# Elu drained from PSUM by ScalarE, and norms without affine applied by ScalarE, in a four-block graph attention kernel

**Profile.** The page is one execution under the profiler, slowest core; times in us unless marked ns, Lnnn a source line. Parts: engine busy times, 40 slices in busy tenths (PEclk is TensorE's granted clock), DMA queues, the critical chain, the costliest instruction groups (busy, mean ns, idle before and its releaser), DMA issues. The chain is left out here.

```text
span 3917.7 us, 45428 instructions
## 1 busy us (share of the span) xinstructions
PE 3561.7 (91%) x15414; PEld 2511.2 (64%) x15604; DVE 2628.6 (67%) x8159; ACT 1343.9 (34%) x2337; POOL 288.1 (7%) x214
## 2 busy tenths in 40 slices
PE   4899999997889999998788999999888899999986
PEld 2666666665656666666565666666665666666665
DVE  3766665687576666667758666667866866666776
ACT  2433333233533333323453333332344333332243
POOL 0000000100000001010000000011000000001000
PEclk9999999999999999999999999999999999999998
DMA  4100000011100000010110000001010000000000
GB/s 126 43 1 1 22 1 33 2 64 34 43 1 1 2 21 14 20 33 33 43 33 1 1 22 1 33 1 63 3 54 22 1 1 22 1 22 1 1 1 22
DMA packets 48774, 82.26 MB, mean 21 GB/s; under 512 B 5504, under 2 KB 36640, under 8 KB 48544
## 3 DMA queue, kind: packets, MB, share of 16 engines
q1 hardware_dynamic: 48544, 79.35, 6.2%
HBM read 70.96 MB, written 8.39 MB: 20 GB/s over the span
## 5 line engine op out<-in xcount | busy, mean ns | idle before, releaser
L1011 PE MATMUL acc<-feat,p 128*128 128x258 f32 x4096 | 1014.7, 394 | 34.6 <-DVE e L1344 16.5
L1011 PEld LDWEIGHTS acc<-feat,p 128*128 128x128 f32 x4096 | 799.8, 197 | 206.9 <-issue 59.2
L1415 DVE SCALAR_TENSOR_TENSOR xt<-s_row,n8t,vu 128x512 f32<-128x512 f32 x768 | 561.3, 746 | 440.4 <-PE vu L990 199.4
L1144 ACT ACTIVATE p<-xt,st 128x512 f32<-128x512 f32 x640 | 453.9, 723 | 1048.7 <-DVE xt L1415 1025.0
L1047 PE MATMUL vu<-yT,w 128*128 128x512 f32 x1536 | 726.9, 601 | 0.0
L1059 PE MATMUL acc<-w,p 128*128 128x256 f32 x3072 | 725.7, 379 | 1.3
L1059 PEld LDWEIGHTS acc<-w,p 128*128 128x128 f32 x3072 | 583.7, 190 | 212.0 <-issue 136.6
L1249 DVE CUSTOM_DVE_ANT_0 junk<-t_row,mask 128x512 bf16<-128x512 f32 x640 | 402.4, 688 | 373.9 <-ACT t_row L1111 373.5
L1047 PEld LDWEIGHTS vu<-yT,w 128*128 128x128 f32 x1536 | 279.7, 190 | 246.3 <-issue 229.0
L1165 POOL TENSOR_TENSOR rstd<-vare,neg_half 128x4 f32<-128x4 f32 x160 | 175.5, 1097 | 3437.2 <-DVE vare L1300 3437.2
L1153 ACT ACTIVATE p<-vu,b1c 128x512 f32<-128x512 f32 x384 | 262.7, 684 | 408.0 <-PE vu L1047 407.7
(11 more groups left out here) (137 smaller groups left out, 3133.8 us busy)
## 6 DMA issues: line engine op xcount, KB each, us to landing
adj_sb<-in_adj_dram SPq DMA_DIRECT2D x64, 512.0 KB, 4.2
w<-in_L_gnn_W_dram SPq DMA_DIRECT2D x24, 1024.0 KB, 7.4
x_in<-in_x_dram SPq DMA_DIRECT2D x8, 1024.0 KB, 5.5
out_dram<-x_cur SPq DMA_DIRECT2D x16, 512.0 KB, 2.9
ln_const<-in_L_gnn_g_dram SPq DMA_DIRECT2D x6, 128.0 KB, 4.7
ln_const<-in_L_gnn_beta_dram SPq DMA_DIRECT2D x6, 128.0 KB, 5.0
score_v<-in_L_gnn_attn_w_dram SPq DMA_DIRECT2D x3, 256.0 KB, 5.2
s_row<-in_L_gnn_a_dram SPq DMA_DIRECT2D x2, 256.0 KB, 4.9
```

The costliest lines, as they stand in the source:

```text
L1011: last = pe.matmul(acc[:, c, 0:R], p32[:, s, c * P:(c + 1) * P], moving(g, a)[:, j, :], start=(j == 0), stop=(j == NC - 1 and a not in (0, ...
L1144: act.activation(p32[:, s, :], xt[:, A % RING, :], ACT.Exp, bias=t_j).then_inc(p_made, 1)
L1415: dve.scalar_tensor_tensor(out=xt[:, A % RING, :], in0=s8_row[g][:, half * HALF:(half + 1) * HALF], scalar=n8t[g][:, j:j + 1], in1=vu[:, T ...
```

**Timings so far.**

| what | value |
|---|---|
| time, median of 3 | 3915.87 us (3915.07 to 3920.64) |
| profiled execution | 3919.51 us, span 3917.7 us, mean granted TensorE clock 0.974 |
| TensorE matmul busy | 3561.7 us (91%) |
| VectorE busy | 2628.6 us (67%) |
| ScalarE busy | 1343.9 us (34%) |
| GpSimd busy | 288.1 us (7%) |
| VectorE score tile, L1415 | 746 ns, 768 of them |
| VectorE maximum over the mask, L1249 | 688 ns, 640 of them, and 687 ns, 128 of them |
| VectorE plain norms, L1310, four groups of 64 | 88.2 us together |
| VectorE reciprocal of four row sums, L1332 | 182 ns, 80 of them |
| ScalarE exponential of Elu, L1128 | 1044 ns, 32 of them |
| VectorE Elu additions, L1350 and L1353 | 1218 and 1225 ns, 32 of each |

**Computes.**

```python
def _layernorm(x, axis=-1, eps=1e-05):
    m = jnp.mean(x, axis=axis, keepdims=True)
    v = jnp.var(x, axis=axis, keepdims=True)
    return (x - m) / jnp.sqrt(v + eps)

# L0: graph attention: Wh = h @ W; e = leaky_relu(e_i + e_j), masked; h' = softmax(e) @ Wh
#     return jax.nn.elu(h_prime)
# L1: three layers of attention + gelu feed-forward, each with layer norms that have gamma and beta
# L2: graph attention with other weights; h' = softmax(e) @ graph_input
#     return jax.nn.elu(h_prime)
# L3: graph attention with the softmax over the other axis; leaky_relu at the end
x = _layernorm(x + _L0_gnn_ref(x, adj, L0_gnn_W, L0_gnn_a), axis=-1)
x = _layernorm(x + _L1_gnn_ref(x, adj, ...), axis=-1)
x = _layernorm(x + _L2_gnn_ref(x, adj, L2_gnn_W_fc, L2_gnn_W_attn), axis=-1)
x = _layernorm(x + _L3_gnn_ref(x, L3_gnn_W, L3_gnn_a, adj), axis=-1)
```

**Patch.** For attention 0 and 4 the step "take" and "clip" become "grab": VectorE inverts the four row sums, and ScalarE reads each bank of `acc` twice, once with Relu into `e1` and once with Exp into `e2`, both with the inverse as its scale. The bank is free after the second read. VectorE then adds min(e2, 1) to e1, and then adds the residual and -1. Before, VectorE scaled each bank into `e1` and clipped it into `e2`, ScalarE took the exponential of `e2` in one instruction, and VectorE did two additions.

For the norms in PLAIN the step "norm" becomes "plain": VectorE computes -mean * rstd for four chunks, and ScalarE applies `scale * x + bias` chunk by chunk. Whoever waited for `ln_made` or `acc_free` of those steps now waits for `ln_plain` or `acc_read`. `rstd` and the new `nmr` are doubled by graph. In PLAN, steps keep their places but for a few (the norm of own_gat from D14.5 to D13 with A13.5; later score columns of slots 1 and 8 from D6 to D7).

```diff
+PLAIN = ("att0", "att4", "outer", "att5")
     "own_gat": [
-        ("take", ("att", "{a}", 0), "D10"),
-        ("clip", ("{a}", 0), "D10"),
-        ("elu", ("{a}", 0), "D11.5 A10.5"),
+        ("grab", ("att", "{a}", 0), "D10 A10.5"),
+        ("elu", ("{a}", 0), "D11.5"),
         ("stats", ("att{a}", 0), "D12"),
-        ("norm", ("att{a}", 0), "D14.5 G11.5"),
+        ("plain", ("att{a}", 0), "D13 G11.5 A13.5"),
...
     "slot_1": [
-        ("take", ("att", 0, 1), "D2"),
-        ("clip", (0, 1), "D2"),
-        ("elu", (0, 1), "D4 A3"),
+        ("grab", ("att", 0, 1), "D2 A2.5"),
+        ("elu", (0, 1), "D4"),
         ("stats", ("att0", 1), "D4.5"),
-        ("norm", ("att0", 1), "D6 G4"),
+        ("plain", ("att0", 1), "D6 G4 A6"),
         ("cols", (1, (0, 1)), "D0"),
         ("cols", (1, (2, 3)), "D0"),
-        ("cols", (1, (4, 5)), "D6"),
-        ("cols", (1, (6, 7)), "D6"),
+        ("cols", (1, (4, 5)), "D7"),
+        ("cols", (1, (6, 7)), "D7"),
...
# ScalarE
-                        if name == "elu":
-                            act.wait_ge(elu_min, at(elu_min, "clip", g, *rest))
-                            act.activation(e2[:, :, :], e2[:, :, :], ACT.Exp).then_inc(elu_exp, 1)
+                        if name == "grab":
+                            half = rest[2]
+                            act.wait_ge(rinv_made, at(rinv_made, "grab", g, *rest))
+                            for c in range(HC):
+                                k = half * HC + c
+                                act.activation(e1[:, c, :], acc[:, c, 0:D], ACT.Relu, scale=rinv[:, k:k + 1])
+                                act.activation(e2[:, c, :], acc[:, c, 0:D], ACT.Exp, scale=rinv[:, k:k + 1]).then_inc(acc_read, 1)
+                        if name == "plain":
+                            kind, half = rest
+                            act.wait_ge(nmr_made, at(nmr_made, "plain", g, *rest))
+                            xs = nodes((feat if kind == "outer" else x_cur)[G], half)
+                            src = e1 if kind in ("att0", "att4") else xs
+                            dst = nodes(x_in[G], half) if kind == "att0" else xs
+                            for c in range(HC):
+                                k = half * HC + c
+                                last = act.activation(dst[:, c, :], src[:, c, :], ACT.Identity, bias=nmr[G][:, k:k + 1],
+                                                      scale=rstd[G][:, k:k + 1])
+                            last.then_inc(ln_plain, 1)
...
# VectorE
+                        if a in (1, 4):
+                            dve.wait_ge(*normed(g, {1: "att0", 4: "outer"}[a], chunks[0] // HC))
...
+                    def norm_shift(g, name, half):
+                        cs = slice(half * HC, (half + 1) * HC)
+                        dve.wait_ge(rstd_made, at(rstd_made, "plain", g, name, half))
+                        dve.scalar_tensor_tensor(out=nmr[g][:, cs], in0=mv[:, cs, 0], scalar=-1.0, in1=rstd[g][:, cs],
+                                                 op0=ALU.mult, op1=ALU.mult).then_inc(nmr_made, 1)
...
-                            for c in range(HC):
-                                k = half * HC + c
-                                last = dve.tensor_scalar(dst[:, c, :], src[:, c, :], mv[:, k, 0:1], rstd[:, k:k + 1],
-                                                         ALU.subtract, ALU.mult)
...
-                                last = dve.tensor_scalar(e1[:, c, :], acc[:, c, 0:D], rinv[:, k:k + 1], None, ALU.mult)
...
-                        link(dve.scalar_tensor_tensor(out=e1[:, :, :], in0=e1[:, :, :], scalar=0.0,
-                                                      in1=nodes((x_in if a == 0 else feat)[g], half), op0=ALU.max, op1=ALU.add))
-                        dve.wait_ge(elu_exp, at(elu_exp, "elu", g, a, half))
-                        link(dve.scalar_tensor_tensor(out=flat(e1[:, :, :]), in0=flat(e2[:, :, :]), scalar=-1.0,
-                                                      in1=flat(e1[:, :, :]), op0=ALU.add, op1=ALU.add))
+                        dve.wait_ge(acc_read, at(acc_read, "grab", g, "att", a, half))
+                        link(dve.scalar_tensor_tensor(out=flat(e1[:, :, :]), in0=flat(e2[:, :, :]), scalar=1.0,
+                                                      in1=flat(e1[:, :, :]), op0=ALU.min, op1=ALU.add))
+                        link(dve.scalar_tensor_tensor(out=e1[:, :, :], in0=e1[:, :, :], scalar=-1.0,
+                                                      in1=nodes((x_in if a == 0 else feat)[g], half), op0=ALU.add, op1=ALU.add))
+
+                    def invert_sums(g, kind, i, half):
+
+                        dve.wait_ge(tile_done, TILES * pass_index(g, kind, i) + 8 * (half + 1))
+                        dve.reciprocal(rinv[:, half * HC:(half + 1) * HC], acc[:, :, D]).then_inc(rinv_made, 1)
...
-                            dve.tensor_scalar(flat(e2[:, :, :]), flat(e1[:, :, :]), 0.0, None, ALU.min).then_inc(elu_min, 1)
```

More of the change, by code:

```diff
@@ L41 @@
     "spr_made": ("D", {"row_term": 1}), "rr_ps": ("P", {"rr": 2}), "rr_made": ("A", {"rr": 2}),
-    "acc_free": ("D", {"take": 4}), "elu_min": ("D", {"clip": 1}), "r3_made": ("D", {"scale": 1}),
-    "elu_exp": ("A", {"elu": 1}), "hb_made": ("G", {"b2": 1}),
-    "l3_copy": ("A", {"l3": 4}), "var_made": ("D", {"stats": 1}), "rstd_made": ("G", {"norm": 1}), "ln_made": ("D", {"norm": 1}),
+    "acc_free": ("D", {"take": 4}), "rinv_made": ("D", {"grab": 1}), "acc_read": ("A", {"grab": 4}), "r3_made": ("D", {"scale": 1}),
+    "hb_made": ("G", {"b2": 1}),
+    "l3_copy": ("A", {"l3": 4}), "var_made": ("D", {"stats": 1}), "rstd_made": ("G", {"norm": 1, "plain": 1}), "ln_made": ("D", {"norm": 1}),
+    "nmr_made": ("D", {"plain": 1}), "ln_plain": ("A", {"plain": 1}),
 }
@@ L93 @@
         ("stats", ("outer", 0), "D30"),
-        ("norm", ("outer", 0), "D32 G30"),
+        ("plain", ("outer", 0), "D32 G30 A32"),
     ],
@@ L188 @@
     "slot_2": [
-        ("take", ("att", 0, 1), "D2"),
-        ("clip", (0, 1), "D2.5"),
-        ("elu", (0, 1), "D4 A3"),
+        ("grab", ("att", 0, 1), "D2 A2.5"),
+        ("elu", (0, 1), "D4"),
         ("stats", ("att0", 1), "D4.5"),
-        ("norm", ("att0", 1), "D6 G4"),
+        ("plain", ("att0", 1), "D6 G4 A6"),
         ("cols", (1, (0, 1)), "D14"),
@@ L252 @@
         ("stats", ("outer", 1), "D4"),
-        ("norm", ("outer", 1), "D6 G4"),
+        ("plain", ("outer", 1), "D6 G4 A6"),
         ("cols", (4, (0, 1)), "D14"),
@@ L292 @@
         ("stats", ("outer", 1), "D4"),
-        ("norm", ("outer", 1), "D6 G4"),
+        ("plain", ("outer", 1), "D6 G4 A6"),
         ("cols", (4, (0, 1)), "D0"),
         ("cols", (4, (2, 3)), "D0"),
-        ("cols", (4, (4, 5)), "D6"),
+        ("cols", (4, (4, 5)), "D7"),
         ("cols", (4, (6, 7)), "D7"),
@@ L320 @@
     "slot_9": [
-        ("take", ("att", 4, 1), "D2"),
-        ("clip", (4, 1), "D3"),
-        ("elu", (4, 1), "D4 A3"),
+        ("grab", ("att", 4, 1), "D2 A2.5"),
+        ("elu", (4, 1), "D4"),
         ("stats", ("att4", 1), "D4"),
-        ("norm", ("att4", 1), "D6 G4"),
+        ("plain", ("att4", 1), "D6 G4 A6"),
         ("tr", (5, 0), "A4 P1"),
@@ L354 @@
     "slot_10": [
-        ("take", ("att", 4, 1), "D3"),
-        ("clip", (4, 1), "D3"),
-        ("elu", (4, 1), "D4 A3"),
+        ("grab", ("att", 4, 1), "D2 A2.5"),
+        ("elu", (4, 1), "D4"),
         ("stats", ("att4", 1), "D5"),
-        ("norm", ("att4", 1), "D7 G5"),
+        ("plain", ("att4", 1), "D7 G5 A7"),
         ("tr", (5, 0), "A5 P2"),
@@ L399 @@
         ("stats", ("att5", 0), "D4"),
-        ("norm", ("att5", 0), "D6 G4"),
+        ("plain", ("att5", 0), "D6 G4 A6"),
         ("l3_sum", (1,), "D5"),
         ("stats", ("att5", 1), "D5"),
-        ("norm", ("att5", 1), "D7 G4"),
+        ("plain", ("att5", 1), "D7 G4 A7"),
         ("maskT", (0,), "A4 P1"),
@@ L446 @@
         ("stats", ("att5", 0), "D4"),
-        ("norm", ("att5", 0), "D6 G4"),
+        ("plain", ("att5", 0), "D6 G4 A6"),
         ("l3_sum", (1,), "D5"),
         ("stats", ("att5", 1), "D5.5"),
-        ("norm", ("att5", 1), "D7 G5"),
+        ("plain", ("att5", 1), "D7 G5 A7"),
     ],
@@ L623, in build @@
         vare = sb("vare", [P, NC], F32)
-        rstd = sb("rstd", [P, NC], F32)
+        rstd, nmr = pair("rstd", [P, NC], F32), pair("nmr", [P, NC], F32)
         a_col = sb("a_col", [OUT, 2], F32)
@@ L747, in build @@
                  "wh_ps wh_made mean_ps mean_hi mean_lo sp_made rows_ps rows_made t_ps t_made s8_ps s8_made "
-                 "spr_made rr_ps rr_made v_ps x_made p_made tile_done acc_free elu_min elu_exp var_made rstd_made "
+                 "spr_made rr_ps rr_made v_ps x_made p_made tile_done acc_free rinv_made acc_read var_made rstd_made nmr_made ln_plain "
                  "ln_made hb_made r3_made l3_copy dve_step stored_0 stored_1").split()
@@ L752, in build @@
```

(50 more changed lines are left out.)

**Outcome.** New time over old: 1.0324, so slower.

The changed kernel takes 4045.83 us (median of 4, 4041.11 to 4047.37), the kernel before 3918.06 us beside it: 1.0324 times as long, 95% interval 1.0306 to 1.0342, or 128 us slower. The profiled execution took 4046.94 us.

The account below looks back on a forecast made before the run. TensorE was taken to bound the whole span, but VectorE's queue the one-pass slots where the change acts. From 3916 us, 70 gained by VectorE's relief and 47 lost by later drains gave 3893 us, range 3848 to 3950.

Parts of the forecast that it names:

- The place and the mechanism: At accumulator drains: when a bank comes free matters; ScalarE's reads stand behind the fourth tile's exponential; TensorE has little slack.
- that term, 1.5 us at each of 32 drains, 47 us: At the accumulator drains: later banks cost 1.5 us each after VectorE's meanwhile backlog work, 47 us lost.
- the 3.1 us of delay: At each of 32 drains: last bank free some 5.3 us after its tiles instead of 2.1; up to 99 us.
- The pace of the drain: At each drain: ScalarE frees a bank per two reads, 0.76 us, four in 3.0; VectorE released one each 0.48.
- idle two thirds of the span: On ScalarE: about 195 us of added reads and norm applications do not matter in total, given this idle share.
- The gain from VectorE's relief, 70 us of 152: In or beside one-pass slots: net 152 us off VectorE, a little under half where it sets the pace, 70 gained.
- two dense stretches: In one-pass slots (attention 0, 4, 5): VectorE busy 13.8 to 14.7 us of 15, TensorE 10.9 to 12.0.
- counter-case, 3955 us: Whole kernel: drain delay counts fully, 99 us, only 60 us of relief shows; slower overall was given 0.36.

**Why the prediction was wrong.**

The prediction was 3893 us: 70 us gained by taking work off VectorE, 47 us lost by a later drain of the accumulator. The kernel became 128 us slower instead.

The main cause of the 128 us (4045.83 us against 3918.06, ratio 1.0324, interval 1.0306 to 1.0342): the banks of the accumulator come free later, because the drain moved from VectorE, where it stood behind no exponential, to ScalarE, where it stands behind the exponential of the fourth tile ahead. The first bank is free 3.58 us after the inversion of the row sums begins instead of 0.70, at 32 drains. The run that shows it kept all work where it was and held VectorE's drain until that exponential was made: 4020.28 us, 101 us slower than the kernel before. With the drain alone moved to ScalarE it was 4031.86 us, 111 us slower. The other 10 us were not tried apart.

Point by point:

- **The place and the mechanism were right.** The prediction said that what matters is when a bank comes free, that ScalarE's reads would stand behind the fourth exponential, and that TensorE had little slack, as it already waited for the drain. Slots with attention 0 and 4, and the two-pass slot that drains attention 0, hold 122 of the 127 us between the two profiled executions. TensorE's waits for the drain rose from 25.1 to 95.4 us.
- **The step that failed is the size of that term, 1.5 us at each of 32 drains, 47 us.** It took half of the 3.1 us of delay for hidden behind VectorE's backlog. Little was hidden: with the drain alone moved the first bank came 2.9 us later, and TensorE's added waits for the drain were 2.3 us at each (99.5 us in all instead of 25.1). The loss was more than the full delay, 111 us, 3.5 us at each. VectorE can't go on during the stall: its next score tile needs the base that TensorE makes after the tile that is stalled, so its idle time before score tiles rose from 440.4 to 593.7 us over the span. The clock was left out of the term. After 3.61 us of idleness the next eight matmul records took 3.57 us instead of 1.98, at a granted clock of 0.58. The mean granted clock of the kernel fell from 0.974 to 0.964. Taken as time lost, (1 - 0.974) x 3917.7 = 102 us became (1 - 0.964) x 4045.2 = 146 us: 44 us more. With the 70 us of added waits for the drain that is 114 of the 128 us, though it isn't a clean sum, since the clock also falls in stretches where TensorE is not the limit.
- **The pace of the drain was counted, and shortening it gave nothing.** The prediction had the last bank free at 5.3 us, of which 3.0 us were the two reads of each of four banks. With one read of each bank left out the kernel took 4055.20 us, no better than 4045.83, though at a lower mean clock (0.958 instead of 0.964), so the pace isn't priced by itself. In the drain looked at, TensorE's eight matmuls behind the stall took 3.57 us, longer than the 3.0 us in which the four banks come free.
- **A term was missing: the norms.** The prediction took ScalarE's added work to be harmless because it is idle two thirds of the span. The norms alone on ScalarE took 3962.50 us, 42 us slower than the kernel before, and on top of the moved drain about 14 us (4045.83 against 4031.86 us, measured beside different runs of the kernel before). Where VectorE itself reads the normalised features next, it stood idle up to 4.0 us for the handover, 8 times, 26.2 us in the changed kernel, and TensorE for score tiles after it.
- **ScalarE's idle share said nothing of its queue.** The changed kernel with its drain moved ahead of the exponential gained only 27 us: the first bank was free 1.27 us after the inversion began, not far from the 0.70 us of the kernel before, but the mask copies for which TensorE waits then stood behind the drain, and its wait at one such place was 3.47 us instead of 0.56. There was no good place in that queue among the two that were tried. What a held queue costs by itself is less clear. Eight extra ScalarE instructions at each drain, with the banks free as before, cost 52 us (3971.03 us), but they also stood ahead of the exponential of Elu, for which VectorE then waited 41.7 us, a wait that the changed kernel doesn't have. Together with a drain one score tile late they cost 51 us (3971.22 us), where the late drain alone cost 49 (3968.14 us).
- **The gain from VectorE's relief, 70 us of 152, did not show in the changed kernel.** With 29.6 us of norm work left out and nothing moved the kernel took 3908.74 us, 12 us less, 0.4 us for each, close to the share that the prediction took. In the changed kernel VectorE's busy time fell by 153 us, but no kind of one-pass slot got shorter: those of attention 0 went from 482 to 531 us, of attention 4 from 442 to 499, of attention 5 from 526 to 538. In one of the two dense stretches from which the prediction read that VectorE sets the pace, the same work left VectorE as busy as before (14.01 us of 15 instead of 13.84); in the other its work fell from 14.66 to 12.09 us while the stretch, which holds a drain, grew from 15 to 18.6 us. How much of the relief is inside the 128 us, against a loss that would have been larger without it, was not measured apart.
- **The prediction's own counter-case, 3955 us, was the right way, and too small.** It counted the delay in full, 99 us, and still took 60 us of relief off. Without the relief it would have been 3916 + 99 = 4015 us, 31 us short of what came; the norms (14 us on top of the moved drain) and the clock were in neither.

The Trainium skill, page "PSUM — Partial Sum Buffer", section "Engine vs sequencer instructions", says that the queues of ScalarE, VectorE and GpSimd are strict FIFO. This trace agrees: in one drain of the changed kernel the first read starts 1.7 us after the row sums are inverted, right behind two exponentials and the copy of the rows.

The Trainium skill, page "Perfetto Trace Analysis", section "Optimizing Scalar/DVE Operations", says that offloading work to ScalarE may make sense if VectorE is saturated. By that rule this change looked sound; the measurement decides: with VectorE at 14.66 us of 15 in such a stretch the change was 3.2% slower, and 29.6 us of relief alone gave 12 us.

**What to carry to other kernels.**

Before work moves from a full engine to an idle one, find what it releases and what stands in front of it in the new queue: here about 3 us of lateness of an accumulator drain, 32 times, cost 101 us with no work added. An earlier place in the same queue gave back only 27 us, as it made other copies late. A handover back to the engine that gave the work away is a new wait, as the norms showed (42 us). And price a stall of a few microseconds on TensorE with the clock that it loses behind it: eight matmuls that took 1.98 us took 3.40 us after a wait of 3.5.

**What the runs showed of the hardware.**

- ScalarE's reads of 128 x 256 from PSUM with a scale from memory are recorded with 0.45 to 0.48 us, but start every 0.36 us: eight of them take 3.0 us. The norm application, from SBUF to SBUF with scale and bias, is recorded with 0.59 us, four in 2.06 us.
- The Trainium skill, page "Perfetto Trace Analysis", section "Optimizing Scalar/DVE Operations", says that ScalarE's overhead on SBUF is larger than on PSUM (about 93 against 51 ns) and that the recorded latency is about twice that. The trace agrees in direction: 586 ns from SBUF against 478 ns from PSUM for the same shape, though the two differ in their function and bias as well.
- Cutting VectorE's norm from 256 to 32 columns brought it from 411 only to 298 ns.
- The lower clock enlarges small stalls: eight matmul records that took 1.98 us at a granted clock of 1.00, after 0.56 us of idleness, took 3.40 us at 0.58, so mostly at 1.2 instead of 2.4 GHz, after 3.47 us. Neither waits for a bank of the accumulator.
